# GpSimd scales the rows of all eight score tiles before their transposes, and the spreading of inverse row sums is dropped

**Profile.** How to read it: one execution, slowest core, us unless ns; L and a number is a source line. 1 busy time by engine, 2 the same in 40 slices (tenths; PEclk the granted TensorE clock), 3 DMA queues, 4 the chain that set the end, 5 groups by cost and what they waited for, 6 DMA issues and landing times.

```text
span 89.9 us, 1344 instructions
## 1 busy us (share of the span) xinstructions
PE 81.8 (91%) x452; PEld 62.9 (70%) x452; DVE 65.7 (73%) x155; ACT 51.8 (58%) x97; POOL 32.1 (36%) x48
## 2 busy tenths in 40 slices
PE   3989999999999989999999999999998999999400
PEld 1323857687488868889899999999847888488200
DVE  5767983994695883997477588856899979694930
ACT  4253260994358579996985869700037537796620
POOL 6912356697208006804787725000040000002240
PEclk9999999999999999999999999999999999999985
DMA  2899000000000000000000000000000000000183
GB/s 36 323 396 322 0 0 0 0 0 0 0 4 7 0 0 0 0 0 0 7 4 0 0 0 0 0 7 0 0 0 0 0 0 0 0 0 0 58 299 113
DMA packets 2278, 3.54 MB, mean 39 GB/s; under 512 B 224, under 2 KB 1760, under 8 KB 2272
## 3 DMA queue, kind: packets, MB, share of 16 engines
q1 hardware_dynamic: 2128, 3.31, 10.3%
q10 hardware_dynamic: 144, 0.16, 0.7%
HBM read 2.42 MB, written 1.05 MB: 39 GB/s over the span
## 4 chain that ended last, share of the span: by engine, by line
PE 77%; DVE 8%; DMA 5%; ACT 3%; issue 1%; POOL 1%; ACTq 0%; DVEq 0%
PE ps L1127 13%; PE ps L1206 10%; PE ps L1109 8%; PE ps L1094 7%; PE ps L950 6%; DMA pa<-in_pack_a 5%; PE ps L1086 4%; PE ps L993 3%; PE ps L994 3%; PE ps L999 3%; PE ps L1252 2%; PE ps L983 2%; PE ps L939 2%; PE ps L1041 2%; DVE bn_st L795 2%; PE ps L930 2%
## 5 line engine op out<-in xcount | busy, mean ns | idle before, releaser
L746 DVE TENSOR_REDUCE nmx<-ps 128x1 f32<-128x1024 f32 x8 | 9.8, 1223 | 5.5 <-PE ps L1094 5.4
L524 ACT CAST et_h<-ps 128x512 fp32r<-128x512 f32 x16 | 8.6, 590 | 3.4 <-PE ps L1109 2.9
L630 DVE TENSOR_TENSOR et_l<-ps,et_h 128x512 fp32r<-128x512 f32 x16 | 10.2, 683 | 0.4 <-ACT et_h L524 0.4
L518 ACT ACTIVATE ex<-ps,nmx 128x1024 f32<-128x1024 f32 x8 | 9.1, 1133 | 1.7 <-DVE nmx L746 1.7
L930 PE MATMUL ps<-warm 128*128 128x512 bf16 x24 | 7.8, 467 | 1.4 <-POOL warm L342 1.4
L1109 PE MATMUL ps<-ident,ex 128*128 128x128 f32 x64 | 8.4, 274 | 0.0
L1109 PEld LDWEIGHTS ps<-ident,ex 128*128 128x128 f32 x64 | 7.3, 141 | 1.0 <-issue 0.2
L422 POOL TENSOR_TENSOR v<-x_sb,z 128x512 f32<-128x512 f32 x4 | 5.2, 1308 | 5.1 <-ACT x_sb L530 5.0
L1086 PE MATMUL ps<-p_h,t_h 128*128 128x512 f32 x16 | 6.6, 414 | 0.3 <-ACT ex L518 0.3
L1094 PE MATMUL ps<-p_l,t_h 128*128 128x512 f32 x16 | 6.3, 393 | 0.0
L1094 PE MATMUL ps<-p_h,t_l 128*128 128x512 f32 x16 | 6.3, 391 | 0.0
(11 more groups left out here) (204 smaller groups left out, 207.2 us busy)
## 6 DMA issues: line engine op xcount, KB each, us to landing
x_sb<-in_x SPq DMA_DIRECT2D x2, 512.0 KB, 4.4
out<-z SPq DMA_DIRECT2D x4, 128.0 KB, 2.0
out<-z SPq DMA_DIRECT2D x2, 256.0 KB, 2.5
w2t_sb<-in_w2t SPq DMA_DIRECT2D x1, 384.0 KB, 5.5
w3t_sb<-in_w3t SPq DMA_DIRECT2D x1, 384.0 KB, 5.8
pb<-in_pack_b SPq DMA_DIRECT2D x1, 164.0 KB, 4.9
pa<-in_pack_a ACTq DMA_DIRECT2D x1, 152.0 KB, 4.2
wz_sb<-in_wz2t SPq DMA_DIRECT2D x1, 128.0 KB, 5.3
```

What stands on the lines that cost most here:

```text
L518: nc.scalar.activation(ex[:, i % 2, :], pair(SCORE[i]), ACT.Exp, bias=nmx[:, i:i + 1], accum_out=rsum[:, i:i + 1]).then_inc(ex_done, 1)
L524: nc.scalar.copy(et_h[:, b * HT:(b + 1) * HT, ms(i)], bank(TRANS + b).rearrange("p (j n) -> p j n", j=HT)).then_inc(eth_ready, 1)
L630: return nc.vector.tensor_tensor(dst, src, as32(high), ALU.subtract)
L746: nc.vector.tensor_reduce(nmx[:, i:i + 1], pair(SCORE[i]), axis=AX.X, op=ALU.max, negate=True).then_inc(mx_done, 1)
```

**Old kernel.**

| what | value |
|---|---|
| time, median of 3 runs | 92.08 us (91.71 to 92.48) |
| the profiled execution: time, span | 91.88 us, 89.9 us |
| TensorE busy | 81.8 us, 91% of the span |
| VectorE busy | 65.7 us, 73% |
| ScalarE busy | 51.8 us, 58% |
| GpSimd busy | 32.1 us, 36% |
| mean granted clock of TensorE | 0.983 |

**Computes.**

```python
x = _L0_conv_ref(x, ...)     # masked grouped convolutions with a residual
x = _L1_conv_ref(x, W_down)  # z + 0.3 * W_down^T W_down normalised(z)
x = _L2_conv_ref(x, ...)
x = _L3_conv_ref(x, ...)     # a polynomial kernel and a group norm

def _L2_conv_ref(x, Wt, Wp, Wg, Wz, gamma, beta):
    b, C, h, w = x.shape
    N = h * w
    xf = x.reshape(b, C, N)
    t = jnp.einsum('pc,bcn->bpn', Wt, xf)
    p = jnp.einsum('pc,bcn->bpn', Wp, xf)
    g = jnp.einsum('pc,bcn->bpn', Wg, xf)
    att = jax.nn.softmax(jnp.einsum('bpn,bpm->bnm', t, p), axis=-1)
    y = jnp.einsum('bnm,bpm->bpn', att, g)
    z = jnp.einsum('cp,bpn->bcn', Wz, y).reshape(b, C, h, w)
    mean = z.mean(axis=(0, 2, 3), keepdims=True)
    var = z.var(axis=(0, 2, 3), keepdims=True)
    zn = (z - mean) * jax.lax.rsqrt(var + BN_EPS)
    zn = zn * gamma.reshape(1, C, 1, 1) + beta.reshape(1, C, 1, 1)
    return zn + x
```

**Change tried.** GpSimd multiplies the exponentials of every tile by their inverse row sums, in place, before TensorE transposes them. In its program the scalings of tiles 0 and 1 stand before the split of g, those of tiles 2 and 3 behind it, and those of tiles 4 to 7 each behind one addition of the gain. VectorE takes the reciprocal of each tile's sums by itself. `row_sums`, its copy on ScalarE and the multiply in the first weighted sum are gone; the third quarter of the weighted sums, in the PSUM bank that the spread sums had shared, waits for the last gain copy instead.

```diff
...
             pool.wait_ge(w3h_ready, 1)
             nc.gpsimd.tensor_tensor(w3_l[:, :, :], w3t_sb[:, :, :], as32(w3_h[:, :, :]), ALU.subtract).then_inc(w3l_ready, 1)
 
+            def scaled_rows(i):
+                pool.wait_ge(rinv_done, i + 1)
+                nc.gpsimd.tensor_scalar(ex[:, i % 2, :], ex[:, i % 2, :], rinv[:, i:i + 1], 0.0, ALU.mult, ALU.add).then_inc(exn_done, 1)
+
+            def add_z(i):
+                m, h = divmod(i, 2)
+                pool.wait_ge(z_ready[h * KT + m], 1)
+                pool.wait_ge(v0_ready, i + 1)
+                nc.gpsimd.tensor_tensor(v[:, m, hs(h)], v0[:, m, hs(h)], z[:, m, hs(h)], ALU.add).then_inc(v_ready, 1)
+
+            scaled_rows(0)
+            scaled_rows(1)
+
             g_flat = [t[:, :, :].rearrange("p j c -> p (j c)") for t in (g2_h, g2_l)]
             pool.wait_ge(g2t_ready, 2)
             nc.gpsimd.tensor_scalar(g_flat[0], g2t[:, :], 1.0, 0.0, ALU.mult, ALU.add).then_inc(g2h_ready, 1)
             pool.wait_ge(g2h_ready, 1)
             nc.gpsimd.tensor_tensor(g_flat[1], g2t[:, :], as32(g_flat[0]), ALU.subtract).then_inc(g2l_ready, 1)
 
-
-            def scaled_rows(i):
-                pool.wait_ge(rinv_done, i - HT + 2)
-                nc.gpsimd.tensor_scalar(ex[:, i % 2, :], ex[:, i % 2, :], rinv[:, i:i + 1], 0.0, ALU.mult, ALU.add).then_inc(exn_done, 1)
-
+            scaled_rows(2)
+            scaled_rows(3)
             for i in range(2 * KT):
-                m, h = divmod(i, 2)
-                if i >= 2:
-                    scaled_rows(HT + i - 2)
-                pool.wait_ge(z_ready[h * KT + m], 1)
-                pool.wait_ge(v0_ready, i + 1)
-                nc.gpsimd.tensor_tensor(v[:, m, hs(h)], v0[:, m, hs(h)], z[:, m, hs(h)], ALU.add).then_inc(v_ready, 1)
-            for i in range(NT - 2, NT):
-                scaled_rows(i)
+                add_z(i)
+                scaled_rows(HT + i)
 
             for m in range(KT):
                 pool.wait_ge(bnve_done, m + 1)
...
                     gain_copy(1)
                 if i + 1 < NT:
                     exps(i + 1)
-                if i == HT + 1:
-
-                    act.wait_ge(rb_done, 1)
-                    nc.scalar.copy(rb[:, hs(0)], bank(RINV)).then_inc(rb_ready, 1)
                 transposed_high(i)
                 if i == NT - 2:
 
...
             def weighted_sum(n, c):
                 dve.wait_ge(y2_done, n + 1)
                 if n == 0:
-                    dve.wait_ge(rb_ready, 1)
-                    i = nc.vector.tensor_tensor(y2[:, c], bank(WSUM[0]), rb[:, c], ALU.mult)
+                    i = nc.vector.tensor_copy(y2[:, c], bank(WSUM[0]))
                 else:
                     i = nc.vector.tensor_copy(y2[:, c], ps[:, WSUM[n + 1], qs(n - 1)])
                 i.then_inc(y2_ready, 1)
 
-            def row_inverse(tiles):
-                dve.wait_ge(ex_done, tiles.stop)
-                nc.vector.reciprocal(rinv[:, tiles], rsum[:, tiles]).then_inc(rinv_done, 1)
+            def row_inverse(i):
+                dve.wait_ge(ex_done, i + 1)
+                nc.vector.reciprocal(rinv[:, i:i + 1], rsum[:, i:i + 1]).then_inc(rinv_done, 1)
 
             row_max(0)
             row_max(1)
+            row_inverse(0)
             for i in range(NT):
                 if i + 2 < NT:
                     row_max(i + 2)
                 if i == HT:
                     dve.wait_ge(wz3_in, 16)
                     nc.vector.reduce_sum(wz3_sum[:, :], wz3_sb[:, :], axis=AX.X).then_inc(wz3sum_ready, 1)
-                if i == HT - 1:
-                    row_inverse(slice(0, HT))
-                    row_inverse(slice(HT, HT + 1))
+                if i == 0:
+                    row_inverse(1)
                 if i == NT - 2:
                     weighted_sum(0, hs(0))
                 if i == NT - 1:
...
                     dve.wait_ge(y2h_ready, 1)
                     low(y2_l, y2[:, hs(0)], y2_h).then_inc(y2l_ready, 1)
                 transposed_low(i)
-                if HT - 1 <= i < NT - 2:
-                    row_inverse(slice(i + 2, i + 3))
+                if i + 2 < NT:
+                    row_inverse(i + 2)
             dve.wait_ge(wz2h_ready, 1)
             low(wz2_l, wz2_sb[:, :], wz2_h).then_inc(wz2l_ready, 1)
             weighted_sum(1, qs(2))
...
 
 
             def transposes(i):
-                if i < HT:
-                    pe.wait_ge(ex_done, i + 1)
-                else:
-                    pe.wait_ge(exn_done, i - HT + 1)
+                pe.wait_ge(exn_done, i + 1)
                 for b in range(2):
                     if i == 0:
                         pe.wait_ge(g2_ready, b + 1)
...
                     if q == 0:
                         pe.wait_ge(g2h_ready, 1)
                     if q == 2:
-                        pe.wait_ge(rb_ready, 1)
+                        pe.wait_ge(v0_ready, 2 * KT)
                 for s in range(first, last):
                     n, j = divmod(s, NT)
                     gpart, epart = ((g2_h, et_h), (g2_h, et_l), (g2_l, et_h))[n]
...
                     i.then_inc(y2_done, 1)
 
 
-            def row_sums():
-                pe.wait_ge(rinv_done, 1)
-                pe.wait_ge(v0_ready, 2 * KT)
-                for j in range(HT):
-                    i = nc.tensor.transpose(ps[:, RINV, ms(j)], rinv[:, j:j + 1].broadcast_to([P, P]), ident[:, :])
-                i.then_inc(rb_done, 1)
-
-
             def layer2_first():
                 pe.wait_ge(wz2h_ready, 1)
                 pe.wait_ge(wz2l_ready, 1)
...
                 if i >= 2:
                     q, part = divmod(i - 2, 2)
                     weighted(q, part * W_PRODUCTS // 2, (part + 1) * W_PRODUCTS // 2)
-                if i == HT:
-                    row_sums()
             pe.wait_ge(wz2_in, 16)
             weighted(3, 0, NT)
             layer2_first()
```

More of the change, by code:

```diff
@@ L208, in build @@
         GAIN_BANK = 7
-        RINV = 7
         Z2 = 2
@@ L269, in build @@
             sem(s) for s in ("s_done", "mx_done", "ex_done", "tr_done", "eth_ready", "etl_ready"))
-        rinv_done, exn_done, rb_done, rb_ready, y2_done, y2_ready, y2h_ready, y2l_ready, wz2h_ready, wz2l_ready = (
-            sem(s) for s in ("rinv_done", "exn_done", "rb_done", "rb_ready", "y2_done", "y2_ready", "y2h_ready", "y2l_ready", "wz2h_ready", "wz2l_ready"))
+        rinv_done, exn_done, y2_done, y2_ready, y2h_ready, y2l_ready, wz2h_ready, wz2l_ready = (
+            sem(s) for s in ("rinv_done", "exn_done", "y2_done", "y2_ready", "y2h_ready", "y2l_ready", "wz2h_ready", "wz2l_ready"))
         z2_done, bnst_done, bnmv_done, bnve_done, bnrs_done, bns_done, bnnm_done, bnb_done = (
```

**Estimate beforehand.** TensorE was taken to bound the attention stage: about 2.8 us lost waiting for GpSimd, less 0.44 us of dropped transposes, with a tenth for hand-overs, gave +2.5 us on 92.08, hence 94.6 us, range 93.9 to 96.0.

**After the run.** Slower: a run takes 1.9% more time than it did.

The ratio to the kernel before is 1.0189 (95% interval 1.0105 to 1.0273): on its median of 92.12 us that is 1.74 us more. The median of all six executions, 95.33 us, can't be read beside that ratio without one remark: four of the six took 95.2 to 95.7 us, at a mean granted clock of 0.970 to 0.973 where the other two (93.54 and 94.33 us) had 0.989 and 1.000, and the comparison leaves those four out.

The account below looks back on a forecast made before the run.

Parts of the forecast that it names:

- The sum: Whole kernel: 2.8 us lost by TensorE less 0.44, with a tenth for hand-overs, is +2.5 us on 92.08 us, hence 94.6.
- TensorE runs through the attention stage without a gap: From the scores of the third tile to the stage's end, TensorE bounds; a transpose delayed there delays the end.
- this order and this wait: GpSimd: rows of tiles 0 and 1, both halves of the split, then tiles 2 and 3; TensorE loses about 2.8 us.
- 2.8 us later: Transposes of tile 2, begun at 39.59 before, wait for its rows, scaled by 42.41; smaller waits at tiles 0, 1 included.
- the hand-over from VectorE to GpSimd: Ahead of the second scaling, after the maximum of tile 2 ends at 36.30: 0.32 us from reciprocal's start to scaling's start.
- the tenth that the forecast added for hand-overs: End of the sum: a tenth for hand-overs, added to 2.8 - 0.44, giving +2.5 us.
- two smaller waits: TensorE at tiles 0 and 1: waits for GpSimd's scaling, counted as part of the 2.8 us, no size of their own.
- The scaling (1.13 us) and the split: GpSimd: scaling ends near 37.75; split takes 1.14 us to its second half's start and 2.39 us for that, to 41.28.
- The four transposes that spread the inverse row sums: TensorE, attention stage: dropping them saves 0.44 us; the copy after them and the multiply are off the path.
- a time near 97 us: Upward case: new idle of some 2 us halves TensorE's clock for 2.3 us, between two tiles' transposes; no chance given.
- a mean of 0.84 from 80 to 90 us: Evidence for the clock case: granted clock averaged 0.84 where TensorE was busy for 4.27 of 10 us.

**Why the prediction was right about the stage and missed the end.**

The forecast was 94.6 us, 2.5 us more, from a range that began at 93.9 us; the measured ratio of 1.0189 puts the kernel at 1.74 us more, or 93.86 us, just below it and, with an uncertainty of 0.8 us, near enough to have fallen on either side. The direction and the mechanism held up to the end of the stage. The sum lacked a term behind it.

**What bounds the kernel there.** The forecast said that TensorE runs through the attention stage without a gap, so a delayed transpose delays the end. Within the stage that held: the stage, from the scores of tile 2 to the next layer's first product, grew from 26.61 to 28.95 us, and what follows it up to VectorE's last addition took 26.03 and 26.02 us.

**What delays it.** The main cause of the slowdown is the order of GpSimd's program: the 3.5 us split of g stands ahead of the scaling of tile 2's rows, for which TensorE now waits 2.1 us. The forecast had this order and this wait. With the same operations and tile 2's rows scaled ahead of the split, TensorE's waits for GpSimd fell from 2.5 to 0.4 us, the stage was back at 26.66 us, and the kernel took 91.41 us. With the second half of the split done twice, the wait at tile 2 grew from 2.1 to 4.5 us, by just the 2.4 us added. With TensorE's wait filled by matmuls of no use, the transposes still began at the same distance from the scores (8.87 against 8.86 us).

**The size of the wait.** The transposes of tile 2 were put 2.8 us later than before; they came 2.65 us later. The term that was off is the hand-over from VectorE to GpSimd, from the end of the row maximum to the start of the scaling: 0.17 us (37.01 to 37.18), where 0.32 had been taken from a pair of reciprocals that stood behind each other. By luck, the transposes after the wait made up for it: they took 1.09 us where they had taken 0.94, so their end came 2.80 us later. Less the 0.44 us of the dropped transposes that is 2.36 us, and the stage grew by 2.34; the tenth that the forecast added for hand-overs had nothing to pay for. Of the two smaller waits that the forecast counted within it, only the one at tile 1 came (0.4 us). The scaling (1.13 us) and the split (1.14 and 2.39 us to its end) took what their rows of before said. The Trainium skill, "GPSIMD Engine Reference", section 4.1, rates GpSimd at near line rate with one input and about half the speed of VectorE with two; the trace agrees, with 1.05 us for the half of the split that reads one tensor and 2.39 us for the half that reads two (128x1024 each), and with 1.31 us for an addition of two tensors on GpSimd where VectorE takes 0.68 us for a subtraction of two, one of them from PSUM (128x512 each).

**What the dropped part gives.** The four transposes that spread the inverse row sums were put at 0.44 us, and the copy and the multiply behind them at nothing. With only this part dropped from the kernel before, so that the rows of tiles 0 to 3 are never divided by their sums, the stage shortened by 0.43 us and the time by 0.46 us (ratio 0.9950).

**The step that failed.** The sum ended with the stage: what the change does behind it was put at nothing, without a reason, as if all of that would only shift. It doesn't: the last stores ended 0.74 us sooner, and 2.34 - 0.74 = 1.6 us is, with an uncertainty of 0.8 us, the measured 1.74. The reason is the length of GpSimd's program. In the kernel before, a load of instructions on DMA queue 14 moved at 87.5 to 88.0 us, in the middle of the last stores, and SyncE waited 2.6 us for the stores to land. With four scalings more on GpSimd it moved at 55.5 to 56.0 us, and the wait was 1.9 us. That a place in GpSimd's program calls for the load is read from the traces: in the changed kernel, and with its split of g reordered or half of it done twice, the load began 0.15 to 0.43 us after the same operation, the fourth addition of the gain (55.76, 52.59 and 59.05 us). What shows the cause is the kernel before with eight small writes more on GpSimd and nothing else: the load moved to 51 to 52 us, the wait fell to 1.9 us, and the time fell by 0.54 us (ratio 0.9941) with the stage unchanged. The rows for it were there: the page of before lists three packets of an instruction queue, and the DMA view of the last microseconds shows the third.

**The clock.** The forecast kept a time near 97 us for a fall of the granted clock after the new idle stretch. Its evidence, a mean of 0.84 from 80 to 90 us, was no such fall: the clock was 1.00 as long as TensorE worked there, and 0.50 only from 87 us on, behind its last work. In both traces of the changed kernel the clock stayed at 1.00 through the 2.1 us wait and after it. After 4.5 us of idling it fell to 0.50, and it cost 1.6 us of the stage. A wait of twice the length thus brought the clock's penalty too, and the wait of the change did not in the executions that were traced. Whether it does in others stays open, since no trace shows one.

**What to carry to other kernels.**

Before an operation is added to an engine that seems idle, write down that engine's list in program order and add up what will stand ahead of the new operation's consumer; GpSimd was busy for 36% of the span before, and still kept TensorE waiting for 2.1 us, and moving one operation ahead of the split took that away. If a kernel ends with stores, look at which instruction loads fall among them: the length of an engine's program moves them, and eight instructions of no use were worth 0.5 us. And a difference between two kernels is to be cut at marks that both traces have, for a loss in one stretch can hide a gain in another.

**What the runs showed of the hardware that was not expected.**

- **An instruction load can hold up the last stores.** In the kernel before, in a repeat of it and in the one without the spread sums, queue 14's third packet moved between 87.0 and 88.5 us, and the last store took 3.0 to 3.1 us to land; in the kernels with a longer program on GpSimd, it moved between 51 and 60 us, and the longest landing was 2.2 us. In this last stretch of before, the DMA view shows a trickle of 0 to 42 GB/s for some 0.8 us behind the stores' 300 to 440 GB/s. That the queue is GpSimd's follows from its moving with GpSimd's program alone: with the eight writes, the third packet of the other instruction queue, number 8, stayed at 60 to 62 us. How the load holds the store up isn't shown; most of the trickle is at 21 GB/s, about a sixteenth of the rate before it, as if one of the 16 DMA engines had work left (an estimate from these rates).
- The Trainium skill, "Runtime: NRT & Kernel Launch", section "Instruction fetch mechanics", says that each engine's sequencer fills its instruction memory in blocks of 16 KiB by a DMA queue of its own while it executes, and that the cost of a block boundary is mostly hidden. The trace agrees on the queue, and on the hiding at the load of 46.0 us in the kernel before, where GpSimd's operations follow each other without a gap (45.30, 46.39 and 47.68 us); the load at the end was not hidden, and cost 0.5 us of the time (0.7 us of the store wait). Queue 14's three packets come to 0.02 MB, so each of them is smaller than that block.
- **In the traces, the clock fell after 4.5 us of idling and not after 2.1 us.** With the split's second half done twice, the granted clock went from 1.00 to 0.50, that is from 2.4 to 1.2 GHz, once TensorE had begun again, and came back between 48 and 49 us. The Trainium skill, "TensorE: Matmul & The Clock Gate", Part 1, "What's actually happening", tells of these two levels and of idling as what takes the clock down; the trace agrees.
